# A two-layer graph network on one core: the first gather's chunks summed in pairs, the attention matrix's steps respaced, its use moved to the third gather

## The chip, the cores and the metric

One core of a Trainium2 chip runs the whole program as one launch. The metric is the device time of that launch in microseconds. Engines are named as the profile names them: PE (TensorE, with PEld its weight loads), DVE (VectorE), ACT (ScalarE), POOL (GpSimd, which here does nothing but issue indirect DMAs), SP (SyncE, which issues plain DMAs).

## What is computed

6250 nodes with 256 features, 100,000 edges and two layers. Each layer adds a graph convolution and a mixing or attention branch to `x`, then a mixture of experts. Cut to what the change touches:

```python
xn = _layernorm(x)
x = x + _L0_gnn_ref(xn, W, edge_index) + _L0_mix_ref(xn, ...)     # gather 1: sum over edges of scaled rows of xn @ W.T
x = x + _L0_ffn_ref(_layernorm(x), ...)
xn = _layernorm(x)
x = x + _L1_gnn_ref(xn, edge_index, W, b, resW, resb) + _L1_mix_ref(xn, w_qkv, w_out, b_out)
x = x + _L1_ffn_ref(_layernorm(x), ...)

# _L1_gnn_ref, for l in 0, 1 (gathers 2 and 3):
agg = segment_sum(norm[:, None] * (x @ W[l])[src], dst) + b[l]
x = relu(agg + x @ resW + resb)

# _L1_mix_ref: k and v normalised per head, then
dots = einsum('bhnd,bhne->bhde', k, v)
out = einsum('bhnd,bhde->bhne', q, dots) / N      # then out @ w_out.T + b_out
```

As nothing but `q` in the attention branch stays per node after `dots`, the kernel folds the weights of `q`, `dots` and `w_out` into one 256x256 matrix (`mat`), so that the branch is `xn @ mat + b_out`.

## The kernel before, in words

Nodes lie in 49 tiles (`NT`) of 128 rows; `x_all` holds all of them in SBUF. An edge list is sorted by the tile of its target and filled up so that each chunk of 128 edges belongs to one tile. Lanes that fill up, and whole chunks that are left over at the list's end, point at row 0 of the table. `NCH_GNN` is 832 chunks.

`gather_sum` (L535 to L588) adds the messages. For each chunk POOL issues one indirect DMA (L556) that brings 128 rows of 256 floats into a ring of 8 slots of 2 chunks; DVE makes one-hot matrices, four chunks in one instruction (L525); PE multiplies each chunk by its one-hot matrix into PSUM `pp` (L569, two matmul instructions for each product in float32); DVE adds each product to the accumulator `acc` at an offset that it loads from the list (L586). `pp` has two buffers of 2 chunks. POOL reuses a slot when PE has summed it, PE reuses a `pp` buffer when DVE has added it.

The program has three such gathers: gather 1 (layer 0), gathers 2 and 3 (layer 1, one for each of its convolutions). Other work runs beside them. A stage gives each engine a list of steps with marks between 0 and 1, and `run` (L133) merges the stages of one engine by their marks into one fixed order when the program is built; each engine then runs its own list strictly in order. `marked` squeezes a stage into a part of that scale.

- Beside gather 1 stand `mix0` (marks 0 to 0.67: the mixing branch tile by tile, its steps spread by the table `place`) and `gat_list` (0.67 to 1.0: a sort on DVE, with transposes on PE).
- Beside gather 2 stand `attention_matrix` (0 to 0.6) and `attended` (0.6 to 0.97). The first goes, for each tile, through `xn` (DVE normalises, L625), `turn` (PE transposes, L177), `copy` (ACT), `project` (PE, L1988), `keep` (ACT), `square` (DVE, L1946 to L1952), `root` (ACT), `scale` (DVE, L1956 and L1958) and `multiply` (PE, L1996), and ends with three hand-overs between DVE and PE that yield `mat`. The second normalises and transposes each tile again and multiplies it by `resw` (into `res`, for the residual of gather 2) and by `mat` (added to `x_all`).
- Beside gather 3 stands nothing.

The distances between an attention step and the next are the table

```python
place = {"xn": 0.0, "turn": 0.15, "copy": 0.3, "project": 0.45, "keep": 0.6, "square": 0.8, "root": 1.0, "scale": 1.15,
         "multiply": 1.35}
```

in units of one tile's share of the stage.

Of the kernel before, what the change touches and what calls it, by code (L numbers as in the profile page):

```python
# [10 lines left out]
I32 = mybir.dt.int32  # L11
# [5 lines left out]
P = 128  # L17
# [31 lines left out]
NCH_GNN = rounded_chunks(E_GNN)  # L49
NCH_GAT = rounded_chunks(E_GAT)  # L50
# [43 lines left out]
def _program(nc, a, out, top):  # L94
# [329 lines left out]
    def edge_lists(tag, c):  # L424
        return sb(c, f"idx_{tag}", [P, NCH_GNN], I32), sb(c, f"low_{tag}", [P, NCH_GNN]), sb(c, f"tl_{tag}", [1, NCH_GNN], I32)

    def edge_list(lst, key, other, deg, c):
# [18 lines left out]
        unused = sb(c, "unused", [P, NT])  # L446
        edges_in, cnt_made, totalled, inverted = (signal(q) for q in ("edges_in", "cnt_made", "totalled", "inverted"))
# [4 lines left out]
        def vector():  # L452
# [24 lines left out]
            DVE.tensor_scalar(fill[:], fill[:], 127, None, ALU.bitwise_and).then_inc(*dve.up())  # L477
            DVE.wait_ge(*dve.now())
            DVE.tensor_scalar(fill[:], fill[:], -1.0, 128.0, ALU.mult, ALU.add).then_inc(*dve.up())
            DVE.wait_ge(*dve.now())  # L480
            DVE.tensor_scalar(fill[:], fill[:], 127, None, ALU.bitwise_and).then_inc(*dve.up())
            DVE.wait_ge(*dve.now())
            DVE.tensor_scalar(unused[:], fill[:], row_no[:, 0:1], float(65536 + 64 * 256 - 1), ALU.is_le,
                              ALU.mult).then_inc(*dve.up())
            DVE.wait_ge(*dve.now())
            DVE.tensor_tensor(fill[:], first_empty[:], unused[:], ALU.max).then_inc(*dve.up())
            DVE.wait_ge(*dve.now())
            DVE.tensor_scalar(ping[:, cols:cols + NT].bitcast(I32), fill[:], 13, None,
                              ALU.arith_shift_left).then_inc(*dve.up())
            yield from sort_v()  # L490
            yield 0.99
            bits = lanes[:, 0:NCH_GNN].bitcast(I32)
            lo = pong[:, 0:NCH_GNN].bitcast(I32)
            at = ping[0:1, 0:NCH_GNN].bitcast(I32)
            DVE.tensor_scalar(idx[:], bits, 8191, None, ALU.bitwise_and).then_inc(*dve.up())
            DVE.tensor_scalar(lo, bits, 13, 255, ALU.arith_shift_right, ALU.bitwise_and).then_inc(*dve.up())
            DVE.tensor_scalar(at, bits[0:1], 21, 63, ALU.arith_shift_right, ALU.bitwise_and).then_inc(*dve.up())
# [37 lines left out]
    def gather_sum(tag, acc, table, ready, edges_, nch, c):  # L535
# [37 lines left out]
        def vector():  # L573
# [13 lines left out]
            DVE.wait_ge(*added.at(nch))  # L587
        return {"vector": vector, "tensor": tensor, "pool": pool}  # L588
# [1301 lines left out]
    def attention_matrix(mat, space, c):  # L1890
# [5 lines left out]
        def buffer(rows, shape):  # L1896
# [20 lines left out]
        place = {"xn": 0.0, "turn": 0.15, "copy": 0.3, "project": 0.45, "keep": 0.6, "square": 0.8, "root": 1.0, "scale": 1.15,  # L1917
                 "multiply": 1.35}
# [122 lines left out]
    def attended(mat, res, c):  # L2041


        M = 2
        rw = sb(c, "rw", [P, 2, D])
        b = sb(c, "b", [P, 3, D])
# [5 lines left out]
        place = {"xn": 0.0, "turn": 0.2, "copy": 0.4, "multiply": 0.6, "keep": 1.0}  # L2052
# [6 lines left out]
        def vector():  # L2059
# [3 lines left out]
            DVE.wait_ge(*w_in.at(64))  # L2063
            DVE.tensor_tensor(b[:, 0, :], b[:, 0, :], b[:, 1, :], ALU.add).then_inc(*dve.up())
            DVE.wait_ge(*dve.now())
            for at, step, t in order:
                s = t % M
                if step == "xn":
                    yield mark(at)
                    if t >= M:  # L2070
                        DVE.wait_ge(*turned.at(t - M + 1))
                    normalize(xn[:, s, :], t).then_inc(*xn_made.up())
                elif step == "keep":
                    yield mark(at)
                    DVE.wait_ge(*multiplied.at(t + 1))
                    DVE.tensor_tensor(x_all[:, t, :], x_all[:, t, :], banks[:, s, 1, D:2 * D], ALU.add).then_inc(*dve.up())
                    DVE.tensor_tensor(res[:, t, :], banks[:, s, 1, 0:D], b[:, 0, :], ALU.add).then_inc(*kept.up())
                    DVE.wait_ge(*dve.now())
                    DVE.tensor_tensor(x_all[:, t, :], x_all[:, t, :], b[:, 2, :], ALU.add).then_inc(*dve.up())

        def tensor():
# [3 lines left out]
            PE.wait_ge(*w_in.at(64))  # L2085
            for at, step, t in order:
# [26 lines left out]
        def sync():  # L2113
            yield 0.02
            SP.wait_ge(*met.at(3))
            SP.dma_start(rw[:], a["resw"].rearrange("(k p) d -> p k d", p=P)).then_inc(*w_in.up(16))
            SP.dma_start(b[:, 0, :], a["gb"][0:1, :].broadcast_to([P, D])).then_inc(*w_in.up(16))
            SP.dma_start(b[:, 1, :], a["resb"].broadcast_to([P, D])).then_inc(*w_in.up(16))
            SP.dma_start(b[:, 2, :], a["bout"].broadcast_to([P, D])).then_inc(*w_in.up(16))
        return {"vector": vector, "tensor": tensor, "scalar": scalar, "sync": sync}  # L2120

# [572 lines left out]
    with ExitStack() as layers:  # L2694
# [4 lines left out]
        with ExitStack() as c:  # L2699
# [3 lines left out]
            list0 = edge_lists("l0", c)  # L2703
            with ExitStack() as d:
                listing, deg_made = edge_list(list0, edges("src", GNN_ROWS), edges("dst", GNN_ROWS), deg_src, d)
# [116 lines left out]
```

## Time and profile before

| what | value |
|---|---|
| median of 3 runs | 7064.41 us (7061.21 to 7067.07) |
| profiled execution | 7058.27 us |
| its span | 7056.8 us |
| granted TensorE clock, mean | 0.760 of full speed |
| busy share: PE, PEld, DVE, ACT, POOL | 65%, 47%, 57%, 16%, 55% |
| L556 (indirect DMAs of the gathers) | 2496, 2467.6 us busy, mean 989 ns |
| L569 (products of the gathers) | 4992 instructions, 1814.3 us busy |
| L586 (adds of the gathers) | 2496, 1047.7 us busy, mean 420 ns |

The busy shares are means over stages that have different limits, so the prediction reads each gather by itself. POOL's rows are issues: one indirect DMA keeps POOL for some 0.95 us, and the next follows after 0.30 us if nothing holds it. Where POOL waits for PE, the row names `pp` as the releaser.

### The profile page before, as it was taken

Reading aid. Unit: us, or ns where it says so; the run is one execution under the profiler, and the core shown is the slowest. Engines: PE = TensorE matmul, PEld = TensorE weight load, DVE = VectorE, ACT = ScalarE, POOL = GpSimd, SP = SyncE. Lnnn points to the kernel's source line nnn. Section 1 sums busy time; section 2 is a strip of 40 time slices with the busy share of each in tenths; the row PEclk is TensorE's granted clock in tenths of the full one; section 3 lists DMA queues with packets and bytes.
Section 4 is the critical chain, followed back from the end, with each engine's and each line's share of the span. In section 5 each row is a group of like instructions: output and inputs, shape, how many; then the busy total and the mean of one; then the engine's idle time right before and its main releaser. Section 6 shows DMA issues by size and latency. Waiting matters only on the chain. (4 is left out here: it accounts for less than half of the span.)

```text
span 7056.8 us, 60448 instructions
## 1 busy us (share of the span) xinstructions
PE 4608.5 (65%) x18445; PEld 3327.4 (47%) x18445; DVE 4018.2 (57%) x8541; ACT 1155.1 (16%) x2513; POOL 3877.4 (55%) x3852
## 2 busy tenths in 40 slices
PE   6567777666572129999247777777777777536774
PEld 5445555534562116666134444555644444335664
DVE  9867777898676843222465555565344444463223
ACT  1324444300100002222121110000200000022221
POOL 0055555577187777777316555677277777503332
PEclk9778888856555559999568888898866666558997
DMA  1022222233101122222242222334233333421114
GB/s 48 32 85 71 71 72 69 85 93 90 32 8 19 20 47 58 62 53 58 76 149 86 77 77 77 88 102 99 74 103 103 103 103 103 80 85 46 49 47 136
DMA packets 299794, 517.46 MB, mean 73 GB/s; under 512 B 75114, under 2 KB 205534, under 8 KB 299346
## 3 DMA queue, kind: packets, MB, share of 16 engines
q0 software_dynamic: 166496, 370.06, 21.1%
q1 hardware_dynamic: 119188, 134.38, 5.7%
q10 hardware_dynamic: 13790, 9.16, 0.4%
q8 instruction: 152, 2.49, 0.2%
q14 instruction: 168, 1.38, 0.1%
HBM read 425.49 MB, written 87.84 MB: 73 GB/s over the span
## 5 line engine op out<-in xcount | busy, mean ns | idle before, releaser
L556 POOL DMA_INDIRECT row_slot<-table,idx_l x2496 | 2467.6, 989 | 1977.4 <-issue 883.6
L569 PE MATMUL pp<-row_slot,oh 128*128 128x256 f32 x4992 | 1814.3, 506 | 697.5 <-issue 355.1
L586 DVE TENSOR_TENSOR acc<-acc,pp 128x256 f32 x2496 | 1047.7, 420 | 1403.9 <-PE pp L569 1163.1
L569 PEld LDWEIGHTS pp<-row_slot,oh 128*128 128x128 f32 x4992 | 1146.7, 249 | 1274.0 <-issue 1050.6
L1363 POOL DMA_INDIRECT rows<-gat_table,gat_idx x1024 | 1082.9, 1058 | 461.7 <-issue 311.8
L525 DVE TENSOR_TENSOR oh<-iota_row,low_l 128x512 f32<-128x512 f32 x624 | 427.0, 684 | 0.9 <-ACTq L129 0.6
L267 PE MATMUL cnt<-at_hist,oh_hist 125*128 125x49 bf16 (+1 forms) x2624 | 278.5, 279 | 157.1 <-DVE at_hist L255 156.6
L1807 PE MATMUL ps_h<-xnt,w 128*128 128x512 f32 (+1 forms) x832 | 371.7, 582 | 5.6 <-ACT ht L1838 5.1
L1818 PE MATMUL ps_y<-w,ht 128*128 128x256 f32 x1568 | 355.7, 380 | 0.7 <-ACT ht L1838 0.5
L267 PEld LDWEIGHTS cnt<-at_hist,oh_hist 125*128 125x128 bf16 (+1 forms) x2624 | 252.0, 149 | 183.5 <-DVE at_hist L255 142.8
L1818 PEld LDWEIGHTS ps_y<-w,ht 128*128 128x128 f32 x1568 | 299.3, 191 | 83.2 <-issue 38.2
L1784 DVE TENSOR_TENSOR ys<-ps_y,b 128x512 f32<-128x512 f32 (+1 forms) x100 | 68.3, 684 | 445.9 <-PE ps_y L1818 445.6
L2593 PE MATMUL ps_h<-xt,w1s 128*128 128x256 f32 x896 | 228.8, 414 | 140.5 <-issue 140.2
L2532 POOL DMA_INDIRECT routed<-yr,row_at x112 | 122.3, 1092 | 358.8 <-DVE yr L2563 341.7
L2563 DVE COPY yr<-ps_y 128x512 f32<-128x512 f32 x56 | 38.7, 692 | 456.4 <-PE ps_y L2604 456.4
L2593 PEld LDWEIGHTS ps_h<-xt,w1s 128*128 128x128 f32 x896 | 181.4, 207 | 187.6 <-issue 160.3
L410 PE MATMUL turn_ps<-ident,pong 128*128 128x128 f32 x192 | 49.1, 430 | 337.1 <-DVEq L349 337.1
L1807 PEld LDWEIGHTS ps_h<-xnt,w 128*128 128x128 f32 x832 | 153.9, 195 | 132.8 <-issue 119.5
L410 PEld LDWEIGHTS turn_ps<-ident,pong 128*128 128x128 f32 x192 | 37.6, 222 | 350.4 <-DVEq L349 350.4
L2604 PE MATMUL ps_y<-w2s,ht 128*128 128x256 f32 x896 | 202.5, 380 | 0.0
L1988 PE MATMUL ps_kv<-res,xnt 128*128 128x512 f32 x392 | 191.8, 634 | 0.0
L619 ACT ACTIVATE rstd<-rstd 128x49 f32<-128x49 f32 x3 | 0.7, 245 | 1145.9 <-DVE rstd L613 1145.9
(537 smaller groups left out, 6871.2 us busy)
## 6 DMA issues: line engine op xcount, KB each, us to landing
row_slot<-table,idx_l POOLq DMA_INDIRECT x2496, 2.8
y<-outputs SPq DMA_DIRECT2D x28, 896.0 KB, 11.2
outputs<-ys SPq DMA_DIRECT2D x48, 512.0 KB, 2.9
table<-acc SPq DMA_DIRECT2D x21, 896.0 KB, 4.1
rows<-gat_table,gat_idx POOLq DMA_INDIRECT x1024, 2.4
y<-routed SPq DMA_DIRECT2D x14, 896.0 KB, 11.3
gat_partial<-result SPq DMA_DIRECT2D x16, 768.0 KB, 4.5
w<-in_w SPq DMA_DIRECT2D x24, 512.0 KB, 9.4
```

The costliest lines, as they stand in the source:

```text
L267: mm = PE.matmul(cnt[:, 0:NT], oh[0:rows, g % 2, :, k], at[0:rows, g % 2, :, k], start=(g == 0 and k == 0), stop=(g == groups - 1 and k == ...
L525: return DVE.tensor_tensor(dst, iota_row[:].unsqueeze(1).broadcast_to([P, n, P]), low.broadcast_to([P, n, P]), ALU.is_equal)
L556: POOL.indirect_dma_start(row_slot[:, s, u, :], None, table, bass.IndirectOffsetOnAxis(ap=idx[:, g * U + u:g * U + u + 1], axis=0)).then_i ...
L569: mm = PE.matmul(pp[:, g % 2, u, :], oh[:, g // 2 % 2, g % 2 * U + u, :], row_slot[:, g % RING, u, :], start=True, stop=True)
L586: DVE.tensor_tensor(at, at, pp[:, g % 2, u, :], ALU.add).then_inc(*added.up())
L1363: POOL.indirect_dma_start(rows[:, b % 2, f, :], None, table, bass.IndirectOffsetOnAxis(ap=idx[:, b * BC + f:b * BC + f + 1], axis=0)).then ...
L1807: mm = PE.matmul(ps_h[:, q % 2, 0:tiles(b) * P], w1[:, e, k, q * P:(q + 1) * P], xnt[:, b % 2, k, 0:tiles(b) * P], start=(k == 0), stop=(k ...
L1818: mm = PE.matmul(ps_y[:, pair % 2, k * D:(k + 1) * D], ht[:, m % 2, h, j * P:(j + 1) * P], w2[:, e, h, :], start=(h == 0), stop=(h == 3))
L1988: mm = PE.matmul(ps_kv[:, s, h, :], xnt[:, s, k * P:(k + 1) * P], wkv[:, k, NH * h:NH * h + NH, :].rearrange("p h e -> p (h e)"), start=(k ...
L2532: POOL.indirect_dma_start(outs, bass.IndirectOffsetOnAxis(ap=row_at[:, 2 * k + u:2 * k + u + 1], axis=0), yr[:, k % YR, u, :], None).then_ ...
L2593: mm = PE.matmul(ps_h[:, h // 2, h % 2 * 2 * P:(h % 2 + 1) * 2 * P], w1s[:, i % WR, k, h * P:(h + 1) * P], xt[:, i % XT, k, :], start=(k = ...
L2604: mm = PE.matmul(ps_y[:, i % 2, u * D:(u + 1) * D], ht[:, i % 2, h, u * P:(u + 1) * P], w2s[:, i % WR, h, :], start=(h == 0), stop=(h == 3))
```

## The change

Three things, in words. The first layer's list is filled up in units of 256 edges (`NCH_PAIRED` = 880 chunks), so that two neighbouring chunks always share a tile; a new function `gather_pairs` takes the place of `gather_sum` in gather 1 and sums the two chunks of a pair in one PSUM accumulation, with one add for the pair. Its groups hold 4 chunks (2 pairs), its ring 4 slots of 4 chunks, its `pp` two buffers of 2 pairs. The steps of `attention_matrix` are set further apart, and the stage gets 0 to 0.72. `attended` is split: `residual` (the product with `resw`) stays beside gather 2 at 0.72 to 0.97, and the new `attended` (the product with `mat` and `x_all`) runs beside gather 3 at 0 to 0.95, with its own normalising and transposes.

```diff
-def rounded_chunks(n_edges):
+def rounded_chunks(n_edges, unit=P):
...
-    most = (n_edges + NT * (P - 1)) // P
+    most = (n_edges + NT * (unit - 1)) // unit * (unit // P)
     return -(-most // (8 * U)) * 8 * U
...
+NCH_PAIRED = rounded_chunks(E_GNN, 2 * P)
...
+            for q in range(unit // P):
+                if q:
+                    DVE.tensor_scalar(fill[:], fill[:], -float(P), None, ALU.add).then_inc(*dve.up())
+                    DVE.wait_ge(*dve.now())
+                DVE.tensor_scalar(unused[:], fill[:], row_no[:, 0:1], float(65536 + 64 * 256 - 1), ALU.is_le,
+                                  ALU.mult).then_inc(*dve.up())
...
+    def gather_pairs(tag, acc, table, ready, edges_, nch, c):
...
+        PAIRS, SLOTS = 2, 4
+        many = PAIRS * U
+        groups = nch // many
...
+        order = tuple(skewed(groups, {"add": 2, "onehots": 0, "sum": 1}))
...
+                if g >= SLOTS:
+                    POOL.wait_ge(*summed.at(g - SLOTS + 1))
+                for u in range(many):
+                    POOL.indirect_dma_start(row_slot[:, s, u, :], None, table,
...
+                    PE.wait_ge(*oh_made.at(g + 1))
+                    PE.wait_ge(*got[g % SLOTS].at(16 * many * (g // SLOTS + 1)))
+                    if g >= 2:
+                        PE.wait_ge(*added.at(PAIRS * (g - 1)))
+                    for q in range(PAIRS):
+                        for u in range(U):
+                            mm = PE.matmul(pp[:, g % 2, q, :], oh[:, g % 2, q * U + u, :], row_slot[:, g % SLOTS, q * U + u, :],
+                                           start=(u == 0), stop=(u == U - 1))
+                    mm.then_inc(*summed.up())
...
+                    DVE.wait_ge(*summed.at(g + 1))
+                    for q in range(PAIRS):
+                        at = flat[:, bass.ds(offsets[q], D)]
...
+                        DVE.tensor_tensor(at, at, pp[:, g % 2, q, :], ALU.add).then_inc(*added.up())
...
-        place = {"xn": 0.0, "turn": 0.15, "copy": 0.3, "project": 0.45, "keep": 0.6, "square": 0.8, "root": 1.0, "scale": 1.15,
-                 "multiply": 1.35}
+        place = {"xn": 0.0, "turn": 0.5, "copy": 0.9, "project": 1.3, "keep": 1.7, "square": 2.1, "root": 2.5, "scale": 2.8,
+                 "multiply": 3.3}
...
-    def attended(mat, res, c):
+    def product(weight, rows, bias, keep, c):
...
-        place = {"xn": 0.0, "turn": 0.2, "copy": 0.4, "multiply": 0.6, "keep": 1.0}
+        place = {"xn": 0.0, "turn": 0.4, "copy": 0.8, "multiply": 1.2, "keep": 1.6}
...
-                    for q, m in enumerate((rw, mat)):
-                        for k in range(2):
-                            mm = PE.matmul(banks[:, s, 1, q * D:(q + 1) * D], xnt[:, s, k * P:(k + 1) * P], m[:, k, :],
-                                           start=(k == 0), stop=(k == 1))
+                    for k in range(2):
+                        mm = PE.matmul(banks[:, s, 1, 0:D], xnt[:, s, k * P:(k + 1) * P], m[:, k, :], start=(k == 0), stop=(k == 1))
...
+    def attended(mat, c):
+
+        def keep(t, product, bias):
+            DVE.tensor_tensor(x_all[:, t, :], x_all[:, t, :], product, ALU.add).then_inc(*dve.up())
+            DVE.wait_ge(*dve.now())
+            return DVE.tensor_tensor(x_all[:, t, :], x_all[:, t, :], bias, ALU.add)
+        return product(mat, None, (a["bout"],), keep, c)
+
+    def residual(res, c):
+
+        def keep(t, product, bias):
+            return DVE.tensor_tensor(res[:, t, :], product, bias, ALU.add)
+        return product(None, a["resw"], (a["gb"][0:1, :], a["resb"]), keep, c)
...
-                gather = gather_sum("l0", acc, table0, table0_there.at(16 * 7), list0, NCH_GNN, d)
+                gather = gather_pairs("l0", acc, table0, table0_there.at(16 * 7), list0, NCH_PAIRED, d)
...
-                            use = attended(mat, res, e)
-                        run(gather, marked(matrix, 0.0, 0.6), marked(use, 0.6, 0.97))
+                            kept_x = residual(res, e)
+                        run(gather, marked(matrix, 0.0, 0.72), marked(kept_x, 0.72, 0.97))
                     else:
-                        run(gather)
+                        with ExitStack() as e:
+                            use = attended(mat, e)
+                        run(gather, marked(use, 0.0, 0.95))
```

How it moves instructions stands at three places. First PE beside gather 1, one tile in the middle of `mix0`. Before (`pp` is the gather's sum, `zt` and `wq` the projection, `rest` the last product of a tile, `ident` marks transposes, `pw` the grouped product):

```order
L569 MATMUL pp<-row_slot,oh 128x256 x2
L981 MATMUL banks<-wq,zt 128x384 x4
L569 MATMUL pp<-row_slot,oh 128x256 x2
L1005 MATMUL banks<-rest,rt 128x256 x4
L569 MATMUL pp<-row_slot,oh 128x256 x2
L988 MATMUL banks<-ident,y 128x128 x6
L569 MATMUL pp<-row_slot,oh 128x256 x2
L177 MATMUL banks<-ident,xn 128x128 x2
L569 MATMUL pp<-row_slot,oh 128x256 x2
L994 MATMUL banks<-pw,rt 128x128 x6
L177 MATMUL banks<-ident,vv 128x128 x4
```

and with the change:

```order
L634 MATMUL pp<-row_slot,oh 128x256 x4
L1070 MATMUL banks<-rest,rt 128x256 x4
L1053 MATMUL banks<-ident,y 128x128 x6
L634 MATMUL pp<-row_slot,oh 128x256 x4
L178 MATMUL banks<-ident,xn 128x128 x2
L1059 MATMUL banks<-pw,rt 128x128 x6
L178 MATMUL banks<-ident,vv 128x128 x4
L634 MATMUL pp<-row_slot,oh 128x256 x4
L1046 MATMUL banks<-wq,zt 128x384 x4
```

The sums come in fours instead of twos, and two steps of the mixing now often stand side by side.

Second DVE at the same place, from one tile's large reciprocal (`rt<-rt`) on. With the change (`acc<-acc,pp` is the gather's add, `vv` the attended values that PE transposes next, `oh` the one-hot matrices of four chunks):

```order
L999 SCALAR_TENSOR_TENSOR ft<-banks,nn,bres 128x256
L531 TENSOR_TENSOR oh<-iota_row,low_l 128x512
L984 RECIPROCAL rt<-rt 128x512
L988 SCALAR_TENSOR_TENSOR vv<-y,nn,rt 128x512
L990 TENSOR_TENSOR vv<-vv,y 128x512
L536 TENSOR_LOAD tl_l
L651 ISA
L651 TENSOR_TENSOR acc<-acc,pp 128x256
L651 ISA
L651 TENSOR_TENSOR acc<-acc,pp 128x256
```

Before, each pair of adds belonged to 2 chunks; now it belongs to 4. Here none is left between `ft` and `vv`, where before one stood behind the reciprocal.

Third PE beside gather 2, one tile and a half of `attention_matrix`. Before (`ps_d` is `multiply`, `xnt` marks `project`, `ident` marks `turn`):

```order
L177 MATMUL ps_kv<-ident,xn 128x128 x2
L569 MATMUL pp<-row_slot,oh 128x256 x2
L1996 MATMUL ps_d<-res 64x64 x8
L569 MATMUL pp<-row_slot,oh 128x256 x2
L1988 MATMUL ps_kv<-res,xnt 128x512 x4
L569 MATMUL pp<-row_slot,oh 128x256 x6
L177 MATMUL ps_kv<-ident,xn 128x128 x2
```

and with the change:

```order
L178 MATMUL ps_kv<-ident,xn 128x128 x2
L575 MATMUL pp<-row_slot,oh 128x256 x8
L2061 MATMUL ps_d<-res 64x64 x8
L2053 MATMUL ps_kv<-res,xnt 128x512 x4
L575 MATMUL pp<-row_slot,oh 128x256 x2
L178 MATMUL ps_kv<-ident,xn 128x128 x2
L575 MATMUL pp<-row_slot,oh 128x256 x10
```

`multiply` and `project` now stand side by side, and they belong to tiles two steps apart; four to five groups of the gather lie between `turn` and the next of the attention's steps.

## Rows read from the trace of the kernel before

**Rows 1.** Busy time by stretch: mixing, list, matrix, use, gather 3.

```profile
core 0: us, PE busy (x) PEld busy (x) DVE busy (x) ACT busy (x) POOL busy (x), PEclk, DMA share, GB/s
383.00:1393.00 1010.00, 731.76 (x3104) 563.87 (x3104) 776.93 (x1545) 423.85 (x981) 550.70 (x566) 0.87 0.27 76
1393.00:1797.00 404.00, 254.47 (x666) 165.77 (x666) 357.05 (x716) 8.36 (x14) 273.89 (x267) 0.65 0.36 90
3677.00:4525.00 848.00, 612.87 (x2318) 396.46 (x2318) 474.77 (x968) 79.12 (x147) 512.64 (x508) 0.81 0.28 80
4525.00:4948.00 423.00, 301.84 (x1150) 223.50 (x1150) 253.18 (x612) 18.77 (x49) 319.86 (x325) 0.90 0.42 102
5067.00:6151.00 1084.00, 757.97 (x1664) 443.39 (x1664) 473.44 (x1038) 0.00 (x0) 810.54 (x832) 0.62 0.38 102
```

**Rows 2.** Waits, 383 to 1393 us: total us, times, longest.

```profile
POOL row_slot L556 <- PE pp L569: 329.0, 139, 8.9
...
PE pp L569 <- DVE acc L586: 103.2, 62, 9.4
...
PE banks L177 <- DVE ft L934: 73.0, 46, 2.7
PE banks L177 <- DVE vv L925: 66.2, 28, 7.1
```

**Rows 3.** Waits, 3677 to 4525 us (matrix).

```profile
POOL row_slot L556 <- PE pp L569: 211.1, 102, 10.8
...
PE ps_kv L177 <- DVE xn L625: 185.7, 49, 4.5
```

**Rows 4.** Groups by line, 383 to 1393 us (busy us, mean ns | idle before).

```profile
L556 POOL DMA_INDIRECT row_slot<-table,idx_l x566 | 551.4, 974 | 840.9 <-DVEq L129 381.7 <-PE pp L569 329.0 <-issue 130.2
L569 PE MATMUL pp<-row_slot,oh 128*128 128x256 f32 x1112 | 317.8, 418 | 115.9 <-DVE acc L586 103.2 <-DMA row_slot<-table,idx_l 12.7
L586 DVE TENSOR_TENSOR acc<-acc,pp 128x256 f32 x556 | 231.4, 416 | 201.3 <-PE pp L569 137.0 <-issue 19.5 <-DVE acc L586 6.2
...
L525 DVE TENSOR_TENSOR oh<-iota_row,low_l 128x512 f32<-128x512 f32 x141 | 96.0, 681 | 0.1
```

**Rows 5.** Groups by line, 1393 to 1797 us.

```profile
L556 POOL DMA_INDIRECT row_slot<-table,idx_l x267 | 274.4, 1028 | 106.3 <-issue 71.2 <-PE pp L569 35.1
...
L586 DVE TENSOR_TENSOR acc<-acc,pp 128x256 f32 x276 | 115.5, 418 | 44.1 <-PE pp L569 19.7 <-DVE acc L586 2.6 <-DVE pong L325 1.7
```

**Rows 6.** Groups by line, 3677 to 4525 us.

```profile
L556 POOL DMA_INDIRECT row_slot<-table,idx_l x508 | 512.8, 1010 | 551.9 <-issue 340.8 <-PE pp L569 211.1
L569 PE MATMUL pp<-row_slot,oh 128*128 128x256 f32 x992 | 306.5, 449 | 44.6 <-DVE acc L586 28.9 <-DMA row_slot<-table,idx_l 15.7
```

**Rows 7.** Groups by line, 4525 to 4945 us.

```profile
L556 POOL DMA_INDIRECT row_slot<-table,idx_l x325 | 320.7, 987 | 99.0 <-issue 93.8 <-PE pp L569 5.2
...
L2099 PE MATMUL banks<-mat,xnt 128*128 128x256 f32 x196 | 53.5, 398 | 0.0
```

**Rows 8.** Groups by line, 5067 to 6151 us.

```profile
L556 POOL DMA_INDIRECT row_slot<-table,idx_l x832 | 810.5, 974 | 380.0 <-issue 248.3 <-DMA table<-acc 126.8 <-PE pp L569 4.9
```

**Rows 9.** PE in order of time, 737 to 752 us (start, length, what, idle before).

```profile
743.28 1.10 PE L569 MATMUL pp<-row_slot,oh 128*128 128x256 f32 x4 [1.04 <-DVE acc L586]
...
749.48 2.04 PE L569 MATMUL pp<-row_slot,oh 128*128 128x256 f32 x4 [3.68 <-DVE acc L586]
```

**Rows 10.** DVE in order of time, 743 to 750 us.

```profile
745.16 3.34 DVE L919 RECIPROCAL rt<-rt 128x512 f32<-128x512 f32 x1
748.42 0.91 DVE L586 TENSOR_TENSOR acc<-acc,pp 128x256 f32 x2
```

**Rows 11.** Line 556, issue to landing, 4800 to 4880 us.

```profile
DMA to landing us min/median/max: 2.7/2.8/3.9
```

**Rows 12.** Line 556, issue to landing, 4925 to 4945 us.

```profile
DMA to landing us min/median/max: 13.1/13.3/13.6
```

**Rows 13.** Line 625, 4525 to 4945 us: length ns min/median/max, first and last start.

```profile
L625 DVE TENSOR_SCALAR xn<-x_all,mean,rstd x49: 403/408/633, 4541.1 to 4907.6; 128x256 f32<-128x256 f32 x49
```

More of the change, by code:

```diff
@@ L476, in vector @@
             DVE.wait_ge(*dve.now())
[L477 removed]
+            DVE.tensor_scalar(fill[:], fill[:], unit - 1, None, ALU.bitwise_and).then_inc(*dve.up())
             DVE.wait_ge(*dve.now())
[L479 removed]
+            DVE.tensor_scalar(fill[:], fill[:], -1.0, float(unit), ALU.mult, ALU.add).then_inc(*dve.up())
             DVE.wait_ge(*dve.now())
[L481 removed]
+            DVE.tensor_scalar(fill[:], fill[:], unit - 1, None, ALU.bitwise_and).then_inc(*dve.up())
@@ L2051, in attended @@
             signal(f"res_{q}") for q in ("met", "w_in", "xn_made", "turned", "copied", "multiplied", "kept"))
-        place = {"xn": 0.0, "turn": 0.2, "copy": 0.4, "multiply": 0.6, "keep": 1.0}
+        parts = len(bias) + (rows is not None)
+        place = {"xn": 0.0, "turn": 0.4, "copy": 0.8, "multiply": 1.2, "keep": 1.6}
         order = tuple(sorted((t + at, step, t) for t in range(NT) for step, at in place.items()))
@@ L2062, in vector @@
             yield 0.03
-            DVE.wait_ge(*w_in.at(64))
-            DVE.tensor_tensor(b[:, 0, :], b[:, 0, :], b[:, 1, :], ALU.add).then_inc(*dve.up())
-            DVE.wait_ge(*dve.now())
+            DVE.wait_ge(*w_in.at(16 * parts))
+            if len(bias) == 2:
+                DVE.tensor_tensor(b[:, 0, :], b[:, 0, :], b[:, 1, :], ALU.add).then_inc(*dve.up())
+                DVE.wait_ge(*dve.now())
             for at, step, t in order:
@@ L2075, in vector @@
                     DVE.wait_ge(*multiplied.at(t + 1))
[L2076 to L2079, printed above, removed]
+                    keep(t, banks[:, s, 1, 0:D], b[:, 0, :]).then_inc(*kept.up())
         def tensor():
@@ L2084, in tensor @@
             yield 0.03
-            PE.wait_ge(*w_in.at(64))
+            PE.wait_ge(*w_in.at(16 * parts))
+            m = weight if rows is None else rw
             for at, step, t in order:
@@ L2115, in sync @@
             SP.wait_ge(*met.at(3))
[L2116 to L2119, printed above, removed]
+            if rows is not None:
+                SP.dma_start(rw[:], rows.rearrange("(k p) d -> p k d", p=P)).then_inc(*w_in.up(16))
+            for q, row in enumerate(bias):
+                SP.dma_start(b[:, q, :], row.broadcast_to([P, D])).then_inc(*w_in.up(16))
         return {"vector": vector, "tensor": tensor, "scalar": scalar, "sync": sync}
+    def attended(mat, c):
+        def keep(t, product, bias):
+            DVE.tensor_tensor(x_all[:, t, :], x_all[:, t, :], product, ALU.add).then_inc(*dve.up())
+            DVE.wait_ge(*dve.now())
+            return DVE.tensor_tensor(x_all[:, t, :], x_all[:, t, :], bias, ALU.add)
[4 more added lines that the diff above has]
+        return product(None, a["resw"], (a["gb"][0:1, :], a["resb"]), keep, c)
     def gcn1_project(layer, acc, res, table, there):
```

69 lines of the change are left out of this document (49 added, 20 removed).

## The prediction

> **What bounds the kernel now.** The page's busy shares average over stages, so I read the stretches first. In [rows 1] the three gathers take 1010 + 404, 848 + 423 and 1084 us, more than half of the span. Gather 3, which stands alone, shows what POOL can do: 832 issues of 974 ns [rows 8] with 0.30 us between them, 1.27 us for a chunk, and it waits 4.9 us for PE in all. Gather 1 takes 1.70 us for a chunk and gather 2 takes 1.53, with POOL issues about as long [rows 4, 6]. The difference is POOL waiting for a slot that PE has not summed: 329.0 us beside the mixing [rows 2], 35.1 beside the list [rows 5], 211.1 beside the matrix [rows 3], 5.2 beside its use [rows 7].
>
> So PE is late, and the next question is for what. Beside the mixing it waits 103.2 us for the gather's own adds, 73.0 for `ft` and 66.2 for `vv` [rows 2]. [Rows 9, 10] show one case: DVE stands in a reciprocal of 3.34 us, the adds behind it start at 748.42, and PE, whose two `pp` buffers are full, starts its next sum after 3.68 us. Beside the matrix PE waits 185.7 us in 49 waits for `xn` [rows 3]: 3.8 us in every tile, which is nearly all that POOL loses there. Beside the list DVE is busy for 357 of 404 us [rows 1].
>
> **Part 1, gather 1 beside the mixing (1010 us).** The mixing keeps 0.67 of the gather, now 0.67 x 880 = 590 chunks instead of 556.
> - POOL: 590 x (0.974 + 0.30) = 752 us [rows 4].
> - DVE: one add for two chunks, so 295 instead of 556, -261 x 0.416 = -109 us; 8 more one-hot instructions of 0.68 us, +6 [rows 4]. 777 - 109 + 6 = 674 us of work [rows 1].
> - PE: 34 more chunks at 2 x 317.8 / 1112 = 0.57 us, +19. 732 + 19 = 751 us [rows 1, 4]. Accumulating in PSUM takes no further instruction.
> - Waits: `pp` now holds two groups of 4 chunks, so PE may be 8 chunks ahead of the adds instead of 4. That is more than a reciprocal lasts, and the 103 us go. The 139 us for `ft` and `vv` are hand-overs of the mixing itself; PE now has a sum of 4 chunks to do meanwhile, and in the order shown no add stands between `ft` and `vv`. I let half of them stand, 70 us.
>
> PE's 751 + 70 = 821 us then end last. The lower bound is POOL's 752 plus some 20 us of start, 772; the upper one is PE's work with all 139 us, 890. I take 821, in the middle, as nothing shows which hand-over survives: **-189 us**.
>
> **Part 2, gather 1 beside the list (404 us).** 290 chunks remain for it. DVE falls to about 357 - 131 x 0.418 = 302 us [rows 1, 5] and no longer decides. The list's end does: 832 chunks hold 106,496 lanes for 100,000 edges, and with half a chunk lost in each of 49 tiles about 26 chunks at the end hold nothing but lanes on row 0. There the landing climbs from 2.8 to 13.3 us [rows 11, 12], 10.5 / 26 = 0.40 us for each chunk, so such a chunk takes about 1.27 + 0.40 = 1.67 us. In the paired list a tile loses a whole chunk on average: 880 - 782 - 49 leaves about 50. 240 x (1.028 + 0.30) [rows 5] + 50 x 1.67 = 402 us: **-2 us**, bounds -40 (the ring hides the landing) and +20 (the sort's own turns between DVE and PE). The 48 more gathers are counted in these two parts.
>
> **Part 3, gather 2 (848 + 423 us).** POOL's 211.1 us of waiting in 102 waits [rows 3] hold 102 x 0.30 = 31 us that it would stand anyway, so 180 us can be won. `turn` now comes 0.5 of a tile behind `xn`, and a tile has 0.72 x 832 x 0.93 / 51.3 = 10.9 chunks, 14 us: 7 us of room. Before it was 0.15 of 9.4 chunks, 1.4 chunks or under 2 us. The 3.8 us for each tile go. What is late next is PE's work: 613 + (599 - 496) x 2 x 0.309 = 677 us [rows 1, 6] against POOL's 599 x 1.31 = 785 [rows 6]. That fits, but `multiply` and `project` now stand together, and DVE's adds wait for the sum behind them. I leave 30 us for this, the three hand-overs that close the matrix and the meeting of engines: **-150 us**, bounds -180 and -75 (half of the stall finds another place). The product with `resw` beside the last quarter has 208 x 1.29 = 268 us; PE's work there is at most the 302 us of before less 53.5 for `mat` [rows 1, 7], 248: nothing.
>
> **Part 4, gather 3 (1084 us).** PE gets the product with `mat`, 53.5 us at clock 0.90 [rows 7], 78 at this stretch's 0.62, and 98 transposes, a quarter of the product's columns, some 20 more; PE is idle for 1084 - 758 = 326 us [rows 1]. DVE gets 49 x 3 instructions of about 0.41 us, 60 us, and is idle for 611. The steps lie 6 chunks apart, and POOL's ring of 16 chunks covers a step of 2 us. SP loads one bias row, with nothing behind it in its queue. What may show is POOL: its issues last 987 ns beside the use and 974 without [rows 7, 8], 832 x 13 ns = 11 us at most if all of that is the use. **+5 us**, bounds 0 and +30.
>
> The Trainium skill's page "SBUF — State Buffer", section "Who interferes with whom", speaks against this move: `tensor_scalar` on VectorE can take both port pairs, and GpSimd then cannot write its descriptors until it ends. [Rows 7] agree at most in small measure: 49 such `xn` of 408 ns [rows 13] stood there beside 325 issues that were 13 ns longer, 4 us in all. By the page it would be 49 x 0.41 = +20 us here, an estimate in which each one stops POOL for its whole length.
>
> **Part 5, the paired list.** Four more instructions of 49 columns and some waits on DVE ahead of gather 1: **+1 us**.
>
> Sum: -189 - 2 - 150 + 5 + 1 = -335. The profiled execution took 7058.3 us, which gives 6723; the median of the three runs is 6 us above it, so I say **6730 us**. 0.2% is 14 us, about what a measurement can tell from no change.
>
> **The rivals.**
> - *Clock (0.13).* In [rows 9] the same four instructions take 1.10 us after a short wait and 2.04 after 3.68 us of standing: the two levels of 2.4 and 1.2 GHz. If the waits go, the mixing's clock of 0.87 goes to 1, PE's 751 us fall to 653 and POOL decides: 772, another -49, about **6680**. The Trainium skill's page "TensorE: Matmul & The Clock Gate", section "What's actually happening", says the same in general: the slow level is the default and activity lifts it. Against it: PE still stands at hand-overs.
> - *Port lock (0.05).* The 20 us of part 4 instead of 5: **6745**.
> - *The mixing's own chain decides (0.15).* From `vv` to the next `vv` the tile goes DVE, PE, DVE, and its reciprocal stays. Then gather 1 loses only the adds in that chain: 1010 - 109 = 901, 80 us worse than forecast, **6810**. For it: `ft` and `vv` are still waits of their own kind [rows 2].
> - *The matrix's stall moves (0.12).* DVE's `square` and PE's pair of steps block each other, and part 3 gives 75: **6805**. Both together (0.04): 6885.
> - *Slower (0.04).* POOL is now released once for four chunks, and its ring holds four such groups. While it runs freely it reaches the gate three groups, 12 x 1.27 = 15 us, ahead; less 2.8 us of landing, PE may be some 12 us late. POOL's longest stop now is 8.9 us [rows 2], so in a tile whose steps hold PE that long the gate closes and a whole group of 4 x 1.27 = 5 us is lost. If each of some 54 tiles of 18.6 us (1010 / 54) paid that, the mixing would take 54 x 23.7 = 1280 us, +270, and with the rest of the sum (-146) the kernel **7190**. It decides once PE stands for over 12 us between two sums; against it, no more than three steps of the mixing stand between two sums in the order shown.
> - *Gains and losses cancel (0.02).* That the change does not halve the adds is excluded by the order, which shows two adds behind eight instructions of the sum.
>
> **How the numbers follow.** The forecast has 0.45, and with the clock, the lock and the two partial gains 0.94 are faster by over 0.2%. The low end is part 1 and part 3 at their bounds, -49 and -30, and 10 from the list: 6640. The high end is 6730 + 69 (mixing at 890) + 75 (matrix at its bound), rounded to 6870; beyond lie both partial gains together and slower, and a little below the low end.
>
> **What would show it.** POOL's waits for `pp` fall below 100 us in gather 1 and below 50 in gather 2; gather 3 stays within 1084 to 1115 us; PE's wait for `xn` in the matrix is gone; PE waits for the adds beside the mixing less than 30 us; the landing in gather 1's last 60 us climbs over 10 us. The forecast is wrong if gather 1 keeps over 1.55 us for a chunk, if another 3 us wait stands in each tile of the matrix, or if gather 3's POOL waits for PE.

## The result, and the profile after

The changed kernel takes 6755.74 us (median of 4 runs, 6752.57 to 6761.32) beside 7065.63 for the one before in the same set of runs: a ratio of 0.956, 95% interval 0.9547 to 0.958. The forecast was 6730 us, 6640 to 6870. The profiled execution was the longest of its four (6761.3 us).

A stage is read from the timeline, from a gather's first POOL issue to the end of its last add; the mixing ends with its last add to `x_all` (line 1010 after, 945 before), the matrix with the copy of `mat`. us:

| kernel | mixing | list | gather 1 | matrix | use | gather 2 | gather 3 | median, whole |
|---|---|---|---|---|---|---|---|---|
| before | 1010.8 | 401.2 | 1412.0 | 847.3 | 435.5 | 1282.8 | 1080.9 | 7065.6 |
| changed | 870.6 | 406.4 | 1277.0 | 801.6 | 307.1 | 1108.7 | 1092.7 | 6755.7 |
| forecast | -189 | -2 | -191 | | | -150 | +5 | -335 |
| measured | -140 | +5 | -135 | | | -174 | +12 | -310 |

Matrix and use can't be compared in length, as their shares of gather 2 moved. Where nothing was changed in gather 1 (four of the experiments below have the changed kernel's), it took 1267.2 to 1269.8 us, so that 8 us of this execution's 1277.0 are its own.

Busy time by stretch of the changed kernel: mixing, list, matrix, use, gather 3, as in [rows 1].

```profile
core 0: us, PE busy (x) PEld busy (x) DVE busy (x) ACT busy (x) POOL busy (x), PEclk, DMA share, GB/s
385.00:1256.00 871.00, 673.17 (x3170) 531.69 (x3171) 681.84 (x1294) 423.29 (x981) 596.43 (x595) 0.94 0.33 93
1256.00:1662.00 406.00, 232.74 (x698) 167.88 (x696) 312.21 (x583) 8.36 (x14) 289.95 (x286) 0.75 0.45 96
3544.00:4346.00 802.00, 625.31 (x2517) 390.04 (x2518) 530.65 (x1092) 79.19 (x147) 617.75 (x605) 0.89 0.36 101
4346.00:4653.00 307.00, 213.35 (x769) 152.80 (x767) 169.16 (x398) 18.77 (x49) 220.57 (x228) 0.86 0.44 100
4763.00:5856.00 1093.00, 727.08 (x1958) 470.89 (x1958) 528.09 (x1185) 18.78 (x49) 821.93 (x832) 0.72 0.38 100
```

Beside the mixing DVE's work came out at 682 us (forecast 674), PE's at 673 (forecast 751): its clock rose from 0.87 to 0.94, which accounts for most of the difference (751 x 0.87 / 0.94 = 695, an estimate). The mixing still takes 871. The waits there, to be held against [rows 2]:

```profile
POOL row_slot L620 <- PE pp L634: 109.6, 54, 5.1
...
PE banks L178 <- DVE vv L990: 85.2, 43, 5.9
...
PE banks L1059 <- ACT rt L1099: 46.7, 33, 2.6
PE banks L178 <- DVE ft L999: 39.2, 37, 1.8
```

PE's 103 us for the adds have left the list, as forecast. Yet `vv` has grown from 66 to 85 us, and a wait for ScalarE's copy `rt` is new among the large ones: 171 us at three hand-overs where I let 70 stand. Before, `rt` had

```profile
PE banks L994 <- ACT rt L1034: 17.3, 13, 1.7
```

PE in order of time shows where it stands (start, length, what, idle before):

```profile
798.00 1.50 PE L1059 MATMUL banks<-pw,rt 128*128 128x128 f32 x12
802.36 0.74 PE L178 MATMUL banks<-ident,vv 128*128 128x128 f32 x4 [2.86 <-DVE vv L990]
802.89 4.40 PE L1046 MATMUL banks<-wq,zt 128*128 128x384 f32 x8
...
820.89 0.66 PE L178 MATMUL banks<-ident,vv 128*128 128x128 f32 x4 [1.39 <-DVE vv L990]
821.39 2.75 PE L1046 MATMUL banks<-wq,zt 128*128 128x384 f32 x8
```

PE stands for `vv`, and the projection of the next tile (L1046), whose input has long been there, stands behind that turn. After 2.86 us of standing the projection takes 4.40 us (granted clock 0.50 of full speed from 804 to 806 us), after 1.39 us 2.75 (1.00 from 821 to 823): the two levels of [rows 9] again. The long form is not the usual one: 9 of the 49 projections take over 3.5 us. The Trainium skill's page "TensorE: Matmul & The Clock Gate", section "What's actually happening", has activity lift the clock. The trace agrees: PE's large waits came to 260 us in 1010 before and come to 171 in 871 now, and the stretch's clock went from 0.87 to 0.94.

In the matrix of gather 2 PE's 185.7 us for `xn` [rows 3] are gone from the list. What is left of POOL's 211.1 us is the last of these lines:

```profile
PE pp L575 <- DMA row_slot<-table,idx_l: 77.6, 58, 14.6
...
PE pp L575 <- DVE acc L592: 47.2, 86, 5.4
...
POOL row_slot L562 <- PE pp L575: 14.3, 47, 0.3
```

No wait of POOL for `pp` is over 0.3 us, and PE waits for rows: POOL decides. In gather 3 it does so too, with issues of 988 ns where [rows 8] have 974 (832 x 14 ns = 12 us, the whole loss):

```profile
L562 POOL DMA_INDIRECT row_slot<-table,idx_l x832 | 821.9, 988 | 380.6 <-issue 240.6 <-DMA table<-acc 127.5 <-PE pp L575 12.5
```

### The profile page after: what moved, and what is told of

It is laid out like the page before. It is cut to its first block and busy times, and to the rows that moved or that the text cites. A ratio compares the mean times of both kernels' runs of the same rounds, so it can differ in the third digit from the quotient of the medians.

```text
span 6759.9 us, 59679 instructions
## 1 busy us (share of the span) xinstructions
PE 4410.9 (65%) x18639; PEld 3241.1 (48%) x18639; DVE 3902.7 (58%) x8214; ACT 1173.2 (17%) x2562; POOL 3958.2 (59%) x3900
## 5 line engine op out<-in xcount | busy, mean ns | idle before, releaser
L562 POOL DMA_INDIRECT row_slot<-table,idx_l x1664 | 1660.2, 998 | 851.0 <-issue 693.6
L575 PE MATMUL pp<-row_slot,oh 128*128 128x256 f32 x3328 | 1162.5, 485 | 645.6 <-issue 424.8
L620 POOL DMA_INDIRECT row_slot<-table,idx_l x880 | 886.6, 1007 | 749.8 <-DVEq L130 383.4
L592 DVE TENSOR_TENSOR acc<-acc,pp 128x256 f32 x1664 | 700.7, 421 | 971.4 <-PE pp L575 813.0
L575 PEld LDWEIGHTS pp<-row_slot,oh 128*128 128x128 f32 x3328 | 720.5, 237 | 1048.4 <-issue 850.1
L634 PE MATMUL pp<-row_slot,oh 128*128 128x256 f32 x1760 | 504.7, 439 | 178.9 <-issue 109.8
L634 PEld LDWEIGHTS pp<-row_slot,oh 128*128 128x128 f32 x1760 | 377.5, 222 | 277.2 <-issue 149.2
L651 DVE TENSOR_TENSOR acc<-acc,pp 128x256 f32 x440 | 183.7, 417 | 205.0 <-PE pp L634 153.9
L2173 ACT ACTIVATE xnt<-banks 128x256 f32<-128x256 f32 x98 | 37.6, 383 | 1274.2 <-PE banks L178 1274.2
```

Source lines behind the costliest of these rows:

```text
L562: POOL.indirect_dma_start(row_slot[:, s, u, :], None, table, bass.IndirectOffsetOnAxis(ap=idx[:, g * U + u:g * U + u + 1], axis=0)).then_i ...
L575: mm = PE.matmul(pp[:, g % 2, u, :], oh[:, g // 2 % 2, g % 2 * U + u, :], row_slot[:, g % RING, u, :], start=True, stop=True)
L592: DVE.tensor_tensor(at, at, pp[:, g % 2, u, :], ALU.add).then_inc(*added.up())
L620: POOL.indirect_dma_start(row_slot[:, s, u, :], None, table, bass.IndirectOffsetOnAxis(ap=idx[:, g * many + u:g * many + u + 1], axis=0)). ...
L634: mm = PE.matmul(pp[:, g % 2, q, :], oh[:, g % 2, q * U + u, :], row_slot[:, g % SLOTS, q * U + u, :], start=(u == 0), stop=(u == U - 1))
```

## The experiments

Twelve kernels ran, each against the kernel before on the same chip. Theory at the start: beside the mixing a ring of steps (DVE, PE, DVE) ends last, that is, a circle of steps in which each waits for the one ahead and the first waits for the last one of the tile before; the new spacing is what gather 2 gained by; the move of the use gains nothing.

### The parts alone

**Pairs alone.** The kernel before with the changed `edge_list` and `gather_pairs`.

```diff
-                gather = gather_sum("l0", acc, table0, table0_there.at(16 * 7), list0, NCH_GNN, d)
+                gather = gather_pairs("l0", acc, table0, table0_there.at(16 * 7), list0, NCH_PAIRED, d)
```

> Before with the paired list alone. The stages stand alone, by theory: gather 1 then takes what it takes in the changed kernel, 1277 us within 5 (870 beside the mixing, 406 beside the list), gathers 2 and 3 keep 1282 and 1081, and the whole is 7066 - 135 + 1 = 6932 us (6922 to 6942). Rival: the parts reach into each other (the granted clock, or what one stage leaves behind); then gather 1 differs from 1277 by over 15 us or the others move by over 10.

6914.55 us, ratio 0.9793 (0.9778 to 0.9808). Gather 1 takes 1267.2 us (mixing 863.5), gathers 2 and 3 keep 1283.5 and 1081.8. The whole is 8 us under the span that I gave, by gather 1's 10 us. The parts don't reach into each other.

**Spacing alone.** The kernel before with one table of distances changed.

```diff
-        place = {"xn": 0.0, "turn": 0.15, "copy": 0.3, "project": 0.45, "keep": 0.6, "square": 0.8, "root": 1.0, "scale": 1.15,
-                 "multiply": 1.35}
+        place = {"xn": 0.0, "turn": 0.5, "copy": 0.9, "project": 1.3, "keep": 1.7, "square": 2.1, "root": 2.5, "scale": 2.8,
+                 "multiply": 3.3}
```

> Before with the new table of the matrix's steps alone; the use keeps its place beside gather 2. Theory: the wait of PE for xn (185.7 us) was what gather 2 lost, so the matrix's stretch falls by 140 to 180 us, POOL's waits for PE there from 211 to under 50, and the whole is 7066 - 150 = 6916 (6885 to 6925). Rival: the share of the gather that the matrix got (0.72 for 0.6), or the use moved away, made the gain; then the spacing alone gives less than 80 us and PE's wait comes back under another name.

6892.94 us, ratio 0.9761 (0.9746 to 0.9776). The matrix falls from 847.3 to 681.8 us with the same 508 chunks. POOL's wait there, 211.1 us before:

```profile
POOL row_slot L556 <- PE pp L569: 10.7, 35, 0.4
```

The rival is out: the table alone gives 162 of gather 2's 174 us. The other 12 lie in the share of 0.72 and the wider spacing of the product; which, wasn't tried. The two parts alone gain 146 and 168 us, 314 together, where the whole change gained 310.

**Use back beside gather 2.** The changed kernel with `attended` as before, for both matrices, at the new spacing.

```diff
-                        run(gather, marked(matrix, 0.0, 0.72), marked(kept_x, 0.72, 0.97))
+                        run(gather, marked(matrix, 0.0, 0.72), marked(use, 0.72, 0.97))
...
-                        run(gather, marked(use, 0.0, 0.95))
+                        run(gather)
```

> The changed kernel with the use beside gather 2 again (one product with both matrices, with the new spacing, after 0.72). Theory: the move itself buys nothing. Gather 3 falls from 1093 to 1081 us, the last quarter of gather 2 takes 53.5 us more of PE and some 40 of DVE, both idle there for 90 us and more, so gather 2 takes 1109 to 1120 and the whole is 6745 to 6757 (changed kernel 6756). Rival: the move paid for the 24 us by which gather 2 came out better than forecast; then gather 2 rises by over 20 us and the whole is over 6765.

6736.75 us, ratio 0.9537 (0.9522 to 0.9551), below the span given. Gather 3 is back at 1080.7 us and its issues at 975 ns; gather 2 takes 1107.4 (1108.7 changed). So the rival is out: the move buys nothing and costs 12 us in gather 3. Of the 22 us between the two profiled executions 7 more lie in gather 1, which is the same code in both (1277.0 and 1269.8), and are no gain of this edit.

### Gather 3's longer issues

**Normalising on ScalarE.** The normalises beside gather 3 and beside gather 2's last quarter leave DVE. The main lines:

```diff
-                    normalize(xn[:, s, :], t).then_inc(*xn_made.up())
+                    ACTE.activation(xn[:, s, :], x_all[:, t, :], ACT.Identity, scale=rstd[:, t:t + 1],
+                                    bias=less[:, t:t + 1]).then_inc(*xn_made.up())
```

> The changed kernel with the normalising of both products (49 tiles beside gather 2's last quarter, 49 beside gather 3) on ScalarE. Theory: gather 3's 12 us come from POOL's issues (988 ns for 974), and these wait for the port while VectorE normalises; so the issues fall back to 974 to 978 ns, gather 3 to 1081 to 1085, and the whole to about 6745. Rival: the issues are longer for another reason (more traffic, the adds to x_all); then they stay at 985 ns or more, and the whole stays at 6752 to 6758.

6755.24 us, ratio 0.9564 (0.9551 to 0.9577). Theory wrong, rival right: issues 988 ns, gather 3 1090.5 us.

**Bias in PSUM.** Beside gather 3 PE adds the bias with one more matmul, and DVE's second add goes.

```diff
+                        mm = PE.matmul(banks[:, s, 1, 0:D], ones[0:1, 0:P], b[0:1, 0, :], start=False, stop=True)
...
-            DVE.tensor_tensor(x_all[:, t, :], x_all[:, t, :], product, ALU.add).then_inc(*dve.up())
-            DVE.wait_ge(*dve.now())
-            return DVE.tensor_tensor(x_all[:, t, :], x_all[:, t, :], bias, ALU.add)
+            return DVE.tensor_tensor(x_all[:, t, :], x_all[:, t, :], product, ALU.add)
```

> The changed kernel with the bias beside gather 3 added by PE in PSUM (one more matmul of one row for each tile) and no longer by VectorE. Theory: POOL's longer issues beside gather 3 come with VectorE's instructions that read SBUF alone, and the bias add is one of these (50 of them overlap 18 of the 124 issues over 1.0 us); the mean falls from 988 to about 980 ns, and gather 3 from 1093 to 1084 to 1088 us. Rival: it is the denser work on VectorE that shifts the one-hots under the issues; then the mean stays at 985 ns or more and gather 3 at 1090 to 1094.

6746.41 us, ratio 0.956 (0.9547 to 0.9573); gather 3 takes 1087.0 us. Groups by line, gather 3:

```profile
L562 POOL DMA_INDIRECT row_slot<-table,idx_l x832 | 818.3, 984 | 380.1 <-issue 240.6 <-DMA table<-acc 127.0 <-PE pp L575 12.5
```

Between theory and rival: 822 to 818 us of issues, a third of the 11 us. POOL and DVE in order of time, in the changed kernel's gather 3, show what lengthens an issue:

```profile
5001.09 1.40 POOL L562 DMA_INDIRECT row_slot<-table,idx_l  x1 [0.30 <-issue]
...
5005.30 0.95 POOL L562 DMA_INDIRECT row_slot<-table,idx_l  x1 [0.30 <-issue]
...
5011.54 1.20 POOL L562 DMA_INDIRECT row_slot<-table,idx_l  x1 [0.30 <-issue]
```

```profile
5000.99 0.69 DVE L531 TENSOR_TENSOR oh<-iota_row,low_l 128x512 f32<-128x512 f32 x1
...
5005.94 0.68 DVE L531 TENSOR_TENSOR oh<-iota_row,low_l 128x512 f32<-128x512 f32 x1
...
5011.23 0.68 DVE L531 TENSOR_TENSOR oh<-iota_row,low_l 128x512 f32<-128x512 f32 x1
```

The first and the third issue begin while a one-hot instruction runs, and end 0.81 and 0.83 us after it; the second was under way when the one-hot began, and keeps its 0.95 us. So it is throughout. In gather 3 alone (before) all 111 of the 832 issues over 1.0 us began during a one-hot and ended 0.81 to 0.83 us after its end, while none of the 183 issues in which a one-hot began was that long.

The traces also tell what DVE's added work does. It puts hardly more issues under a one-hot (160 begin during one in the changed kernel, 153 before), but more of the one-hot is then left, 0.36 us on the mean for 0.27. The time by which the one-hots lengthen gather 3's issues past 0.946 us comes to 23.6 to 24.8 us without the use there (before, `use_back`, `best`) and to 31.5 to 34.8 with it (changed, `act_norm`, `bias_psum`, `spread_empty`). The changed kernel's 33.5 us are 9.6 more than before; its issues that began during a bias add, whose two operands lie in SBUF too, give 1.6 us, those during a normalise 0.3. That is the 11 us. Why more of the one-hot is left is not shown.

### What holds the mixing

**A short reciprocal.** It inverts 64 of 512 denominators in a row and leaves the others as they are.

```diff
-                    DVE.reciprocal(den[:, s], den[:, s]).then_inc(*dve.up())
+                    DVE.reciprocal(den[:, s, 0:2], den[:, s, 0:2]).then_inc(*dve.up())
```

> The changed kernel with the mixing's reciprocal over 64 of its 512 columns (the other denominators stay uninverted). Theory: what ends last beside the mixing is a ring DVE - PE - DVE (ft, reciprocal, vv, PE's turn and projection, bias, ft), and the reciprocal's 3.34 us are in it. So some 2.9 us leave each tile until POOL's own pace ends last: 871 falls to 780 to 800, POOL's waits for pp from 110 to under 40 us, PE's for vv from 85 to under 20, and the whole to about 6670. Rival A: PE's own work and the gate of POOL's ring of four groups decide; then the mixing stays above 840. Rival B: DVE's sum of work decides (682 us of 871); then it falls by no more than 2.9 x 49 x 0.3, to 830.

6672.23 us, ratio 0.9457 (0.9441 to 0.9473); the mixing takes 781.2 us, and POOL waits 4.3 us for `pp` in all. Both rivals are out. PE's wait for `vv` is gone (0.3 us); those for `rt` (39.9) and `ft` (34.8) stand as before and cost nothing now. The edit takes work from DVE too, so that the ring and not DVE's sum decides is seen more plainly in `swap_turn` below.

**A finer gate.** POOL released after two chunks.

```diff
-                if g >= SLOTS:
-                    POOL.wait_ge(*summed.at(g - SLOTS + 1))
                 for u in range(many):
+                    if g >= SLOTS and u % U == 0:
+                        POOL.wait_ge(*summed.at(PAIRS * (g - SLOTS) + u // U + 1))
```

> The changed kernel with POOL released after every two chunks that PE has summed instead of every four (two signals for a group; DVE still adds after both). Theory: the gate is not what is missing; the mixing stays within 8 us of 871 and the whole within 10 us of 6756. Rival (the ring of four groups): POOL's waits for pp fall from 110 to under 60 us, and the mixing by 30 us or more.

6754.75 us, ratio 0.958 (0.9564 to 0.9596); mixing 874.1 us, POOL's waits for `pp` 107.3. The gate costs nothing.

**The norm of `ft` later on ScalarE.**

```diff
-"ft_norm": 3.1
+"ft_norm": 3.4
```

> The changed kernel with ScalarE's norm of ft (square, two roots and a table load) placed behind the copies of rt and zt of the next tiles instead of ahead of them; one number of the mixing's table. Theory: PE's wait for rt (46.7 us) goes, but the ring ft - reciprocal - vv - turn - projection - ft does not get shorter, so the time turns up at vv: the mixing gains 0 to 15 us, the whole 0 to 15. Rival (each hand-over is a cost of its own, as the prediction added them up): the mixing falls by 40 us or more, to 830.

6779.79 us, ratio 0.9609 (0.9593 to 0.9625): slower by 24 us, which neither theory nor rival had; the mixing takes 896.6 us. The wait for `rt` is gone, and its time and more stands in one piece at `vv`:

```profile
PE banks L178 <- DVE vv L990: 143.9, 49, 5.8
```

That is 144 us for 85 + 47 before. PE in order of time, one tile:

```profile
806.95 0.94 PE L178 MATMUL banks<-ident,vv 128*128 128x128 f32 x4 [2.85 <-DVE vv L990]
807.69 4.19 PE L1046 MATMUL banks<-wq,zt 128*128 128x384 f32 x8
```

One long stand in place of two short ones, and behind it the projection, which is in the ring, at the low clock (0.92 over 385 to 1150 us, for 0.94). Over all tiles, first in the changed kernel, then here:

```profile
L1046 PE MATMUL banks<-wq,zt 128*128 128x384 f32 x392 | 149.3, 529 | 0.0
```

```profile
L1046 PE MATMUL banks<-wq,zt 128*128 128x384 f32 x392 | 174.3, 600 | 0.0
```

24 of the 49 projections now take over 3.5 us, for 9, and these 25 us are the loss.

**Projection ahead of the turn, with the later norm,** and ScalarE's copy of the grouped rows ahead of that of the turned ones (the entries of `place` that differ).

```diff
-"project": 0.5, "s_copy": 1.6, "s_norm": 1.68, "o_turn": 2.4, "o_copy": 2.55, "o_project": 2.75, "ft_norm": 3.1
+"project": 0.42, "s_copy": 1.5, "s_norm": 1.52, "o_turn": 2.5, "o_copy": 2.6, "o_project": 2.78, "ft_norm": 3.4
```

> The same, and PE projects the next tile ahead of turning vv instead of behind it, ScalarE copies the grouped rows ahead of the turned ones. Theory: the projection (2.75 us, 4.40 at the slow clock) leaves the ring behind vv and fills the time in which PE waits for vv (85 us); the mixing falls to 790 to 825, PE's waits for vv to under 30 us, the whole to 6680 to 6710. Rival A: DVE's reciprocal and adds alone hold the ring; then it stays above 850. Rival B: PE's work decides; the wait moves to another operand and the mixing stays above 840.

6662.73 us, ratio 0.9441 (0.9426 to 0.9457); the mixing takes 781.7 us. PE in order of time, and the waits:

```profile
809.78 1.50 PE L1059 MATMUL banks<-pw,rt 128*128 128x128 f32 x12
811.12 2.75 PE L1046 MATMUL banks<-wq,zt 128*128 128x384 f32 x8
813.80 0.66 PE L178 MATMUL banks<-ident,vv 128*128 128x128 f32 x4
```

```profile
PE banks L178 <- DVE vv L990: 10.9, 17, 2.1
...
POOL row_slot L620 <- PE pp L634: 4.0, 13, 0.3
```

The projection runs while DVE inverts, none of the 49 takes over 3.5 us, and POOL is the bound. DVE's work is what it was (675 us for 682), so the order of the steps gained this and not their amount.

**The projection alone.** The same without ScalarE's edits.

```diff
-"project": 0.5, "o_turn": 2.4, "o_copy": 2.55, "o_project": 2.75
+"project": 0.42, "o_turn": 2.5, "o_copy": 2.6, "o_project": 2.78
```

> The changed kernel with the projection ahead of the turn of vv alone; the norm of ft and the copies on ScalarE stay where they were. Theory: taking the projection out of the ring behind vv is the edit that counts; the mixing falls from 871 to 780 to 815, and what ScalarE's order adds is under 25 us. Rival: the copies' order made the gain of the run before; then the mixing stays above 840.

6736.96 us, ratio 0.9546 (0.9532 to 0.9561); mixing 850.1 us. I had expected 780 to 815: the expectation failed, and by its number the rival holds. But the rival's own edit, the copies' order alone, was not run. The projection alone gains 19 us, the later norm alone lost 24, all three together gain 93, so the two edits on ScalarE are worth 74 us once the projection has moved. By the waits a second ring, through ScalarE, now ends last:

```profile
PE banks L1059 <- ACT rt L1099: 46.0, 32, 3.0
...
PE banks L1053 <- ACT y L1090: 34.0, 34, 2.0
```

That reading is argued from ScalarE's order: `rt` waits behind the norm of `ft` (a root and at times a table load of 1.28 us), `y` behind the copies that wait for the turn of `vv`. Which of ScalarE's two edits opens it wasn't tried.

### The list's end, and all together

**Empty lanes on rows of their own.** Each filling lane gets its own row number in place of row 0 (and sorts ahead of the unused cells).

```diff
+                DVE.tensor_tensor(ping[:, cols + q * NT:cols + (q + 1) * NT].bitcast(I32), empty[:], some_row[:],
+                                  ALU.bitwise_or).then_inc(*dve.up())
```

> The changed kernel with the lanes that hold no edge pointing each at a row of its own, in both lists, and no longer all at row 0. Theory: chunks whose lanes all read one row land late (13 us for 3), and nothing but the last landing shows, as POOL issues on at its own pace; each of the three gathers ends about 10 us sooner, the whole at 6720 to 6732. Forecast's figure (an empty chunk takes 1.67 us instead of 1.27): 20 us in gather 1 and 10 in each of the others, 6716. Rival: the landing climbs because so many chunks are under way at the end, whatever they read; then nothing changes.

6721.13 us, ratio 0.9527 (0.9512 to 0.9542). Gather 3 takes 1082.2 us with issues as long as in the changed kernel (989 ns), gather 1 takes 1251.8 us. Landing at the end of gather 3, first in the changed kernel (5800 to 5840 us), then here (5790 to 5804):

```profile
DMA to landing us min/median/max: 5.7/9.7/13.9
```

```profile
DMA to landing us min/median/max: 2.7/3.0/3.8
```

From the end of the last issue to the end of the last add pass 6.1 us instead of 17.6. POOL kept its pace meanwhile, so nothing but the last landings showed. In gather 2 the same time falls from 17.3 to 5.9 us, but its issues came out 7 ns longer, and it gains 6 us (1103.1).

**All that paid:** the use back, the second table of the mixing, the spread lanes.

> All that paid, together: the changed kernel with the use beside gather 2 again (worth 19 us alone), the projection ahead of the turn of vv with the later norm (worth 93), and the empty lanes spread (10 to 40, by the run ahead of this one). Theory: they lie in different stages and add up: 6756 - 19 - 93 - 30 = 6614 (6595 to 6640). Rival: gather 1's end at POOL's pace hides one of them; then it stays above 6645.

6615.62 us (6615.0 to 6617.02), ratio 0.9373 (0.9359 to 0.9387). Mixing 781.3, list 383.5, gather 2 1105.7, gather 3 1069.7 us: the gains add up, and the kernel is 140 us faster than the changed one.

## Why the prediction was right, and where not

The whole came out 26 us above the forecast, inside the range. That it came so near is in part luck: part 1 missed by 49 us, part 3 by 24 the other way, and inside part 1 work that I had 78 us too high hid waits that I had 101 us too low.

- **Part 1, the mis-sized term: "I let half of them stand, 70 us".** -189 forecast, -140 measured. The three hand-overs held 171 us, and PE's work was 78 us less than my 751, mostly as the clock rose. Both errors have one root: I summed PE's work and its waits as if either could shrink alone. What decided was the ring that I had as a rival ("the mixing's own chain", 901 us): shortening one member of it, the reciprocal, or taking another out of it, the projection with its copies, gave 781 us each, and work on PE that was not in it then fitted without loss. The rival's mechanism was right and its price 30 us too high; that ring, which I gave 0.15, describes what decides, and my sum does not. So one of my signs failed too: POOL's waits for `pp` in gather 1 came to 121 us (109.6 and 11.4) and not below 100.
- The adds' wait went, as argued, and DVE's sum was 8 us off. The gate of POOL's ring cost nothing: the slower rival had no ground.
- **Part 2**: -2 forecast, +5 in this execution, 0 to +2 in the four others. The 0.40 us that I added for an empty chunk holds in its sum: 26 of them make 10 us, and the spread lanes took 11 from gather 3's end; 50 make 20 us, and in gather 1 they took 13 to 19 (list 389.3 and 383.5 for 402). But POOL is not slowed by it as I wrote: it issues at its usual pace, the landings fall ever further behind, and the last one shows. Only at gather 1's end, where the ring of slots ran out, POOL stood for 5.9 us. In the run with the pairs alone, 1590 to 1630 us, the chunks land after

```profile
DMA to landing us min/median/max: 10.7/16.0/18.9
```

- **Part 3**: -150 forecast, -174 measured. The 30 us that I left for blocks, closing and meeting did not come: POOL's waits were 14.3 and 3.4 us, all of 0.3 us or less, though DVE and PE waited for each other inside. Its ring of slots for 16 chunks covered them.
- **Part 4**: +5 forecast, +12 measured, which is the 11 us that I gave as the most POOL's issues could bring. By the Trainium skill's page "SBUF — State Buffer", section "Who interferes with whom", the normalises were to give 20 us, an estimate in which each stops POOL for its whole length. The trace does not agree with that size: issues that began during a normalise lost 0.3 us in all, and with the normalises on ScalarE nothing changed. More often the normalise itself ran longer: 11 of the 49, all begun 0.43 to 0.62 us into an issue, took 0.45 to 0.63 us for 0.41. What lengthened the issues were the one-hots.
- **Rivals**: none of the others showed; the port lock's 20 us came to 12, and not from the instructions that it named. The clock's had half its condition (0.94), and 0.96 where the ring was opened; there POOL decides at 781 us, 9 above the 772 that I gave it.

## What to carry to other kernels

Where engines hand tiles to each other in a fixed order, find the ring that ends last and ask which of its members needs nothing from the wait ahead of it: such a step is moved across the wait, and all engines' copies of that hand-over with it, since half of the move only closes another ring. A wait removed at one place of a ring turns up at the next, and as one longer stand it can cost clock too. Distance between steps can be worth as much as less work: here one table gave 162 us, and halving the adds 146.

## What the runs showed of the hardware

- When all lanes of a gather's DMA read one row, it lands late: 5.7 to 13.9 us after the issue at the end of gather 3 and 10.7 to 18.9 in the longer run of such chunks in gather 1, but 2.7 to 3.8 with a row for each lane, at the same pace of issue.
- POOL's issue of an indirect DMA (0.95 us) that begins during a VectorE instruction with two operands in SBUF (the one-hots) ends 0.82 us after that instruction if over 0.13 us of it are left, so that it takes up to 1.47 us; a one-hot that begins during the issue does not lengthen it, and neither did an add with one operand in PSUM in any of the 244 issues that began during one (before, gather 3). The Trainium skill's page "SBUF — State Buffer", section "Who interferes with whom", has such an instruction take the read interface alone and infers that descriptor generation is not stopped by it. These traces agree for the later part of an issue and not for its beginning; whether POOL reads its row numbers there, no run here shows.
